# Graph attention on one core: the bias of the first layer's values added in SBUF by GpSimd instead of in PSUM by TensorE

### Which function is being tuned?

```python
def gat_layer(x, mask, W, a_src, a_dst, bias, concat):
    xl = (x @ W).reshape(B, N, H, F)              # the values
    asrc = jnp.einsum('bnhf,hf->bnh', xl, a_src)
    adst = jnp.einsum('bnhf,hf->bnh', xl, a_dst)
    e = jax.nn.leaky_relu(asrc[:, :, None, :] + adst[:, None, :, :], NEG_SLOPE)
    e = jnp.where(mask[..., None], e, NEG_INF)
    attn = jax.nn.softmax(e, axis=1)              # over the sources: its weights add up to 1
    out = jnp.einsum('bsdh,bshf->bdhf', attn, xl)
    ...
    return out + bias
h = jax.nn.elu(gat_layer(x, mask, W1, att_src1, att_dst1, b1, concat=True))
h = gat_layer(h, mask, W2, att_src2, att_dst2, b2, concat=False)
x = layernorm(x + h)
# third layer: the same kind of attention with W and a, no bias; then x = layernorm(x + leaky(...))
```

### What does the change do?

TensorE's product of ones and bias goes, and the first of the six products opens the bank. `bias1` becomes a plain tile with the bias in every partition, filled by four broadcast loads that stand behind the other weights in the queue; two one-partition loads at the head of the queue go, and so does VectorE's preparation of the split bias. GpSimd adds 1 to the loaded bias and adds the tile to each block of `val1`; the heads' products wait for it (`val1_biased`). In slot 4 the additions stand around `set_diag`, with waits for a signal of VectorE ahead of each pair, and `norm_2` comes behind them.

```diff
-        ones_r = sb("ones_r", [P, P], F32R)
-        bias1 = sb("bias1", [P, G, HX], F32R)
+        bias1 = sb("bias1", [P, G, HC])
...
-            sp.dma_start(b1_in[0:1, :], b1_row).then_inc(b1_loaded, 16)
-            sp.dma_start(b1_in[32:33, :], b1_row).then_inc(b1_loaded, 16)
...
+            for h in range(H):
+                c = h % 2 * FX
+                sp.dma_start(bias1[:, h // 2, c:c + F],
+                             b1.rearrange("(o n) -> o n", o=1)[:, h * F:(h + 1) * F].to_broadcast([P, F]))\
+                    .then_inc(b1_loaded, 16)
             for n in range(1, 4):
                 load_x(n)
...
             def norm_2(m):
-                norm_scale(m, 1, moments2, var2, rstd2)
...
+            def shift_bias_1():
+                pool.wait_ge(b1_loaded, 16 * H)
+                for g in range(G):
+                    features = bias1[:, g].rearrange("p (c n) -> p c n", n=FX)[:, :, 0:F]
+                    nc.gpsimd.tensor_scalar(features, features, 1.0, 1.0, ALU.add, ALU.mult).then_inc(bias1_ready, 1)
+            def add_bias_1(n, blocks):
+                for b in blocks:
+                    pool.wait_ge(val1_ready, n * NB + b + 1)
+                    nc.gpsimd.tensor_tensor(val1[n % 2][:, b, :, 0:HC], val1[n % 2][:, b, :, 0:HC], bias1[:], ALU.add)\
+                        .then_inc(val1_biased, 1)
...
+            shift_bias_1()
+            pool.wait_ge(bias1_ready, G)
+            add_bias_1(0, range(NB))
             set_diag(0)
...
-                if pos == 2 and 0 <= n - 2 < B:
-                    norm_scale(n - 2, 0, moments1, var1, rstd1)
                 if pos == 2 and 0 <= n - 1 < B:
...
                     add_bias_2(n - 1)
                 if pos == 2 and 0 <= n - 2 < B:
+                    norm_scale(n - 2, 0, moments1, var1, rstd1)
                     pool.wait_ge(x1n_done, (n - 1) * NB)
...
                 if pos == 4 and n + 1 < B:
                     if n >= 1:
+                        pool.wait_ge(zinv_ready, (units[g - 2].h + 1) * 2)
+                        add_bias_1(n + 1, (0, 1))
                         pool.wait_ge(b_t_ready, units[g + 1].r + 1)
                     set_diag(n + 1)
+                    if n == 0:
+                        add_bias_1(n + 1, (0, 1))
+                if pos == 4 and 0 <= n - 3:
+                    norm_scale(n - 3, 1, moments2, var2, rstd2)
+                if pos == 4 and n + 1 < B:
+                    if n >= 1:
+                        pool.wait_ge(y1_done, units[g - 2].h + 1)
+                    add_bias_1(n + 1, (2, 3))
                 if pos == 4 and 0 <= n - 3:
                     norm_2(n - 3)
...
                 pe.wait_ge(prob_done, u.p + 1)
+                pe.wait_ge(val1_biased, (u.batch + 1) * NB)
...
-                    nc.tensor.matmul(to, ones_r[:], bias1[:, g], start=True, stop=False)
...
-                            ins = nc.tensor.matmul(to, left[:, k, nodes], right[:, k, g], start=False,
+                            ins = nc.tensor.matmul(to, left[:, k, nodes], right[:, k, g], start=(k == 0 and i == 0),
...
-            def shift_bias_1():
-                dve.wait_ge(consts, 10)
-                dve.wait_ge(b1_loaded, 32)
...
-            shift_bias_1()
             fold_1()
```

More of the change, by code:

```diff
@@ L185, in gat_kernel @@
         att2s, att2d, att3 = rows[:, 0:DO], rows[:, DO:2 * DO], rows[:, 2 * DO:4 * DO]
-        b1_in = x1[0]
         const0 = sem("const0")
@@ L264, in gat_kernel @@
         diag_done = sem("diag_done")
+        val1_biased = sem("val1_biased")
         y_lo_ready = sem("y_lo_ready")
@@ L396, in turn_mask @@
                                  transpose=True).then_inc(mt_loaded, 16)
-            b1_row = b1.rearrange("(o n) -> o n", o=1)
-            sp.dma_start(b1_in[0:1, :], b1_row).then_inc(b1_loaded, 16)
-            sp.dma_start(b1_in[32:33, :], b1_row).then_inc(b1_loaded, 16)
             sp.dma_start(row1s, as1.rearrange("(o h) f -> o (h f)", o=1)).then_inc(rows_in, 16)
@@ L447, in _ @@
             nc.gpsimd.memset(ones[:], 1.0).then_inc(consts, 1)
-            nc.gpsimd.memset(ones_r[:].bitcast(F32), 1.0).then_inc(consts, 1)
-            nc.gpsimd.memset(bias1[:].bitcast(F32), 0.0).then_inc(const0, 1)
             nc.gpsimd.memset(w1[:, :, :, 0:HC].rearrange("p k g (c n) -> p k g c n", n=FX)[:, :, :, :, F:FX], 0.0)\
@@ L455, in _ @@
             nc.gpsimd.memset(val2[:, :, DX:DX + 1], 1.0).then_inc(consts, 1)
-            pool.wait_ge(const0, 2)
-            nc.gpsimd.memset(bias1[0:1, :, 0:HC].rearrange("p g (c n) -> p g c n", n=FX)[:, :, :, F:FX].bitcast(F32), 1.0)\
-                .then_inc(consts, 1)
+            nc.gpsimd.memset(bias1[:].rearrange("p g (c n) -> p g c n", n=FX)[:, :, :, F:FX], 1.0).then_inc(consts, 1)
+            pool.wait_ge(const0, 1)
             nc.gpsimd.affine_select(out=ident[:], in_=ident[:], compare_op=ALU.not_equal, fill=1.0, base=0,
                                     pattern=[[-1, P]], channel_multiplier=1).then_inc(consts, 1)
+            pool.wait_ge(consts, 8)
+            nc.gpsimd.tensor_scalar(ident_big[:], ident[:], BIG, 1.0, ALU.mult, ALU.mult).then_inc(consts, 1)
             pool.wait_ge(consts, 9)
-            nc.gpsimd.tensor_scalar(ident_big[:], ident[:], BIG, 1.0, ALU.mult, ALU.mult).then_inc(consts, 1)
-            pool.wait_ge(consts, 10)
             def norm_scale(m, which, moments_sem, var_sem, rstd_sem):
@@ L720, in weight_sums @@
             def weight_sums():
-                pe.wait_ge(folded, 2 * KD * H + G + 2 * KH)
+                pe.wait_ge(folded, 2 * KD * H + 2 * KH)
                 g_wait(0)
@@ L756, in first_heads @@
                     values_1(2, 0)
-            pe.wait_ge(consts, 10)
+            pe.wait_ge(consts, 9)
             spread_weights()
@@ L761, in _ @@
             pe.wait_ge(w1_lo_ready, 1)
-            pe.wait_ge(bias1_ready, 2 * G)
             for b in range(NB):
@@ L939, in first_heads @@
                     x_out(2)
-                    act.wait_ge(folded, 2 * KD * H + G + 2 * KH)
+                    act.wait_ge(folded, 2 * KD * H + 2 * KH)
                     nc.scalar.copy(w2_hi[:], w2).then_inc(w2_hi_ready, 1)
-            act.wait_ge(consts, 10)
+            act.wait_ge(consts, 9)
             nc.scalar.activation(warm[:], neg_one[:], ACT.Exp).then_inc(warmed, 1)
@@ L1224, in fold_1 @@
             def fold_1():
-                dve.wait_ge(consts, 10)
+                dve.wait_ge(consts, 9)
                 for k in range(KD):
```

### What does the profiler show before the change?

How to read it: one execution, slowest core, us unless ns; L and a number is a source line. 1 busy time by engine, 2 the same in 40 slices (tenths; PEclk the granted TensorE clock), 3 DMA queues, 4 the chain that set the end, 5 groups by cost and what they waited for, 6 DMA issues and landing times.

```text
span 865.8 us, 16909 instructions
## 1 busy us (share of the span) xinstructions
PE 824.1 (95%) x5828; PEld 772.9 (89%) x5828; DVE 752.7 (87%) x1978; ACT 698.7 (81%) x1302; POOL 290.3 (34%) x245
## 2 busy tenths in 40 slices
PE   6798979999999999999999999999999999989896
PEld 4688879999999999999999999999999999888775
DVE  6867896989899898989989898998989899896766
ACT  2687858889797988979798897979888897978563
POOL 0002010135343523534351443435243353534422
PEclk9899989999999999999999999999999999999999
DMA  9221325141251525034142504315251421310002
GB/s 247 63 74 35 90 50 135 38 107 65 86 124 50 134 62 138 35 94 116 50 134 62 147 26 113 95 51 138 65 141 41 120 73 32 89 41 13 25 1 73
DMA packets 78819, 70.89 MB, mean 82 GB/s; under 512 B 39308, under 2 KB 57868, under 8 KB 78736
## 3 DMA queue, kind: packets, MB, share of 16 engines
q1 hardware_dynamic: 78736, 69.83, 30.3%
HBM read 52.83 MB, written 8.59 MB: 71 GB/s over the span
## 4 chain that ended last, share of the span: by engine, by line
PE 76%; DVE 11%; ACT 8%; issue 3%; DMA 1%; POOL 0%; SPq 0%; POOLq 0%; DVEq 0%; ACTq 0%
PE bUU L604 22%; PE bG L698 10%; PE bUU L626 10%; PE bUU L615 9%; PE bG L716 8%; PE bG L686 6%; DVE junk L1056 4%; PE bUU L594 2%; ACT att L835 2%; PE bA L564 2%; ACT att L850 2%; PE bB L564 1%; PE bG L677 1%; PE bG L713 1%; DVE att L1118 1%
## 5 line engine op out<-in xcount | busy, mean ns | idle before, releaser
L604 PE MATMUL bUU<-val,att 128*128 128x129 f32 x2048 | 249.6, 275 | 1.5 <-DVE att L1118 1.5
L604 PEld LDWEIGHTS bUU<-val,att 128*128 128x128 f32 x2048 | 240.2, 192 | 3.1 <-issue 2.1
L1118 DVE SCALAR_TENSOR_TENSOR att<-mask_n,att 128x2048 f32<-128x2048 bf16 x64 | 146.1, 2283 | 46.9 <-ACT att L850 46.0
L1056 DVE CUSTOM_DVE_ANT_0 junk<-mask_t,a_rows,val 128x512 bf16<-128x512 bf16 x168 | 124.0, 794 | 0.0
L850 ACT ACTIVATE att<-att 128x2048 f32<-128x2048 f32 x64 | 122.9, 1921 | 0.6
L615 PE MATMUL bUU<-val,att 128*128 128x257 f32 x480 | 113.1, 385 | 2.2 <-DVE att L1114 2.2
L626 PE MATMUL bUU<-val3s,att 128*128 128x256 f32 x480 | 108.3, 379 | 0.2 <-DVE res L1155 0.2
L1056 DVE CUSTOM_DVE_ANT_0 junk<-mask_t,bA,val 128x512 bf16<-128x512 bf16 x152 | 104.1, 740 | 3.9 <-PE bA L564 3.9
L615 PEld LDWEIGHTS bUU<-val,att 128*128 128x128 f32 x480 | 87.7, 190 | 18.2 <-ACT x L862 4.4
L626 PEld LDWEIGHTS bUU<-val3s,att 128*128 128x128 f32 x480 | 90.0, 190 | 12.3 <-DVE res L1155 0.6
L835 ACT ACTIVATE att<-bB,val 128x512 f32<-128x512 f32 x152 | 95.9, 722 | 5.2 <-PE bB L564 5.2
(11 more groups left out here) (134 smaller groups left out, 1818.0 us busy)
## 6 DMA issues: line engine op xcount, KB each, us to landing
adj_in<-in_adj_dram SPq DMA_DIRECT2D x16, 1024.0 KB, 5.7
a_rows<-a_rows_dram SPq DMA_DIRECT2D x56, 256.0 KB, 4.6
x_in<-in_x_dram SPq DMA_DIRECT2D x16, 512.0 KB, 4.8
a_rows<-b_rows_dram SPq DMA_DIRECT2D x28, 256.0 KB, 3.4
out_dram<-act SPq DMA_DIRECT2D x14, 512.0 KB, 2.8
b_rows<-b_rows_dram SPq DMA_DIRECT2D x14, 256.0 KB, 3.2
mask_t<-mask_n SPq DMA_TRANSPOSE x64, 4.2
a_rows_dram<-scores_t SPq DMA_DIRECT2D x56, 2.0 KB
```

The source lines that it names most:

```text
L604: ins = nc.tensor.matmul(to[:, (d % 2) * FX:(d % 2 + 1) * FX], p[:, s, d * P:(d + 1) * P], val1[u.batch % 2][:, s, u.index // 2, values], ...
L1056: nc.vector.tensor_tensor_reduce(junk[:, b] if u.row else att[u.slot % 3][:, b], mask_t[u.batch % 4][:, b], a_rows[:, u.index] if u.by_dma ...
L1118: nc.vector.scalar_tensor_tensor(flat(p), mask_n[u.batch % 3][:, 0:NB * N], BIG, flat(p), ALU.add, ALU.min)\
```

### What were the times without the change?

| | |
|---|---|
| median of three runs | 868.36 us |
| profiled execution, its own time | 867.59 us |
| its span in the profile | 865.8 us |
| TensorE matmul busy | 824.1 us (95%) |
| VectorE busy | 752.7 us (87%) |
| ScalarE busy | 698.7 us (81%) |
| GpSimd busy | 290.3 us (34%) |

### What was predicted before the run?

It took TensorE, busy 49.91 of 50 us, as the bound in the middle. Gains of 11, 1 and 1 us less 2 us at the start made -11 us, or 857 us, 852 to 865 us with 8 chances in 10.

### Did it help?

New time over old: 1.0053, so slower.

The kernel after takes 872.92 us, the median of 19 runs (869.42 to 874.77), against 868.36 us before in the same runs (867.46 to 869.53). The ratio is 1.0053, with a 95% interval of 1.0045 to 1.0062: slower by 4.6 us. The profiled execution took 874.57 us, 1.65 us above the median of its runs, and its span is 872.8 us, 7.0 us longer than the one before; so its trace shows a loss larger than the usual one.

What follows compares the result with a forecast made beforehand.

Steps and rivals of the forecast that it cites:

- A graph shrinks by 0.96 us as long as TensorE stays full: Middle, about 166 to 725 us: eight products of 0.12 us leave TensorE's chain per graph, 11 us off in all.
- the proof offered that nothing else would bind: Middle: TensorE busy 49.91 of 50 us, VectorE 45.55, ScalarE 43.17, GpSimd 19.77; the chain of waits through TensorE alone.
- 2 us were forecast: Early gains: 1 us from two graphs counted half between 66 and 166 us, about 1 us from the first graph's products.
- The sum: Whole kernel: -11 - 1 - 1 + 2 = -11 us, or 857 us.
- the way to the other side: Middle: additions and moved norm hold VectorE 4.8 us per graph; it bounds at 50.4 us, about 873 us; slower: 0.09.
- GpSimd's additions reach TensorE little: Each graph: four additions, some 4.8 us on GpSimd; VectorE keeps 3 to 4 us of slack, so little reaches TensorE.
- The start costs 2 us for late transposes and gives back 1 us: Start: four broadcast loads push transposes back 1.5 to 3 us, charged 2 us; first graph's eight products give about 1 us.

### Why was the prediction wrong?

The main cause: TensorE's list was only one of two limits of the same length. In the kernel before a graph takes 49.98 us in the middle. One limit is TensorE's list with the products of ones and bias, 49.77 us, measured with the other limit shortened. The other is a round of dependences through all engines and a transfer through DRAM (VectorE's shifted targets to DRAM and back to all partitions, ScalarE's weights, its copy that frees a bank, TensorE's second-layer values and on to the next x, back to VectorE), and it holds no product of ones and bias. With the products alone left out of the kernel before, and nothing in their place, a graph took 50.04 us, and the kernel 865.41 us against 867.88 us. So about 2.5 us were to be won (interval 1.6 to 3.7). The change's own costs are larger, about 7 us: the broadcast loads and GpSimd's preparation of the bias at the start, a layer norm that was moved on GpSimd, and the additions for the first graph.

- **A graph shrinks by 0.96 us as long as TensorE stays full (11 us, and 1 us more ahead of 166 us): wrong, and the step that failed.** The price of a product was right (0.12 us on the chain), and the time was taken off TensorE's list: over ten graphs of the kernel after it was busy 493.7 of 503.0 us, where it had been busy 499.5 of 499.8. But the proof offered that nothing else would bind, that VectorE was busy 45.55 and ScalarE 43.17 of 50 us, says nothing of a round in which each engine waits for the one before. Each link of the round has the same length, within 0.07 us, before and with the products out, and TensorE then waits for its bank in all ten graphs. That the transfer through DRAM is one of the links was shown by cutting it: 0.46 us off that link took 0.45 us off the graph, and the kernel to 859.95 us. With that row cut the products were worth about 5 us (865.3 against 859.95 us), without it 2.5 us. Ahead of 216 us the profiled execution without the products was 1.7 us shorter, where 2 us were forecast, but part of that can be its higher granted clock (0.97 against 0.93 from 116 to 166 us). The trace of the kernel before had a sign of the round: in 7 of 10 graphs ScalarE waited for that row, and in 6 of 10 TensorE's next bank came late, by up to 0.4 us.
- **The sum put the moved layer norm at nothing; only the way to the other side named it.** The diff put the last layer norm on GpSimd behind the second pair of additions and a wait for VectorE. With the additions left out that costs 0.35 us per graph, 3.5 us over the ten graphs that were timed: with only the norm put back a graph went from 50.35 to 50.00 us, and the kernel from 870.78 to 867.96 us. The link that grew is VectorE's stretch ahead of the second layer's mask step, 2.85 us before, 3.16 us without the additions and 3.07 us in the kernel after. In it a VectorE instruction on 4 elements per partition begins early in an instruction of the norm and takes 0.3 to 0.5 us in place of 0.16 to 0.19. VectorE's and ScalarE's ways through this part of the round were equal to 0.03 us, so the delay goes into the graph. With the additions kept, the norm's old place was not run.
- **GpSimd's additions reach TensorE little: right in the middle, as far as was tried.** They take 1.29 us each, 5.1 us per graph (4.8 were estimated), and GpSimd's last layer norm takes 7.1 us per graph with them and 4.9 us with them left out. Yet with or without them a graph takes 50.30 or 50.35 us, both with the norm in its new place. The Trainium skill, in "GPSIMD Engine Reference", section "Key points", says that GpSimd shares its SBUF interfaces with VectorE, in contention with instructions that have two SBUF inputs. The traces agree: VectorE's folding of two SBUF inputs took 1.38 us beside the additions and 0.42 us without them, and its maxima over a bank and the mask kept their 0.68 us beside the middle's additions.
- **The start costs 2 us for late transposes and gives back 1 us: the direction was right, the size was not.** By the medians the start costs about 4.4 us, as added up below. The first exponential starts 4.23 us later in the profiled execution. The mechanism was half right: the issue of the transposes starts only 0.24 us later, but it takes 11.04 us and not 6.64 us. With the additions left out and the loads kept the first exponential came 1.2 us late, so 3.0 us go with the first graph's additions, which were placed beside VectorE's foldings (products with the attention vectors) and the transposes. With loads and first additions behind the transposes it came 1.1 us early, and the kernel took 870.04 us. Executions with the same code up to there differ by up to 1.1 us in it, so these parts are known to about 1 us.
- **The way to the other side named the time and not the cause.** It had VectorE held up for the whole of the additions by them and the moved norm, as the bound with 50.4 us of work per graph, and 873 us. The kernel takes 872.92 us, but VectorE is busy 456.0 of 503.0 us over the ten graphs, where it was busy 457.1 of 499.8: it is not the bound, and the agreement in time is luck.

The 4.6 us add up so, by the ratios of the medians, in four steps from one kernel to the next. The product left out wins 2.6 us (ratio 0.9970). The loads, GpSimd's preparation of the bias and its new waits, with the norm in its old place and no additions, cost 2.5 us (0.9999). The norm in its new place costs 2.8 us (1.0031), and the additions 1.9 us (1.0053). Each step is known to about 1.5 us. In the profiled executions the second and the fourth step lie ahead of 216 us and the third in the middle. With loads and first additions late, about 2.3 us come back.

Some of this goes with TensorE's granted clock, which is full in the middle of every profiled execution and lower ahead of 216 us. Its mean over an execution has a median of 0.992 with the product left out, 0.989 in the kernel before and 0.987 in the kernel after. Whether a later start lowers the clock or the clock adds to the loss, no run separates.

### What carries over to other kernels?

An engine that is busy all the time is a limit, but its neighbours' idle time is not the distance to the next one. Before counting on a gain per round of a loop, follow the longest round of dependences that leaves the full engine and comes back, transfers included, and ask where it still has slack: a shortened link tells, as the short row did here. Short waits of other engines that recur once in most rounds, for the same releaser, were the sign here that it was as long. When small jobs are added to an idle engine, price the jobs that they push back as well, by what the other engines do at the new time.

### What was not expected of the hardware?

- Transposes by DMA at the start, 4 of them, took 6.64 us of issue before, 7.75 and 7.53 us with the four broadcast loads ahead, 11.04 us with GpSimd's additions beside them as well, and 5.83 us with loads and additions behind them. Whether the additions slow the transposes themselves, or how, was not tried alone.
- One row of 512 fp32 sent to all 128 partitions took 4.05 us from issue to use, and an eighth of it 3.59 us: cutting the bytes by eight saved only 0.46 us.
- VectorE's instruction on 128x4 elements with two inputs in SBUF took 0.50 us when it began 0.08 us into an instruction of GpSimd's layer norm (128x256, 1.2 us), 0.33 us when it began about 0.25 us into one, and 0.19 us when it began 0.37 us into one. In each case it ended 0.55 to 0.59 us after GpSimd's began, not at its end.
